# A state-space layer and its feed-forward block on eight cores: idle products tied to the arrival of x, squares shared with VectorE, and a new order of calls

## The chip, the cores and the metric

One Trainium2 chip, one launch on 8 of its cores. The time is the device time of the slowest core in microseconds, the median of several runs. The cores share no result: each works out one chunk of 128 tokens.

## The reference, cut to what matters

```python
# x: (1, 1024, 512) fp32; 128 heads of 64, 8 groups, state 128, chunks of 128 tokens
h    = x * rsqrt(mean(x*x, -1) + 1e-5) * norm_w
proj = h @ in_proj_w.T                      # gate 8192 | hidden 8192, B 1024, C 1024 | dt 128
hBC  = silu(causal_conv(proj[hidden,B,C], taps=4) + conv_b)
dt   = softplus(dt + dt_bias);  A = -exp(A_log)
y    = within-chunk part(C x B, decays, hid*dt) + part of the chunks before + Dp*hid
y    = rms_norm_by_group(y * silu(gate)) * gnorm_w
x    = layernorm(x + (x + y @ out_proj_w.T))
x    = layernorm(x + ffn(x))                # int32 weights, hidden 1376, silu(g)*u
```

## The kernel before, in words

Core n gets x rotated so that its own chunk is the last of eight and the seven before it (zero weight where there are none) carry the state. So each core projects all 1024 tokens onto hidden and B, but only its own 128 onto gate and C, and makes its own 128 rows of the output.

Every fp32 product is made of three passes of fp32r: a high part (a copy of ScalarE) and a low part (raw less high, GpSimd) of each operand, high x high, low x high, high x low.

*The head.* SyncE loads x in four pairs of chunks (`load_x`), tile 0 and the step weights. ScalarE squares each chunk and sums it (`squares`), VectorE turns the sums into means (`mean_squares`), GpSimd takes the power -1/2 (`root_x`), VectorE scales the chunk (`norm_tokens`), TensorE turns it into feature rows (`turn_x`), ScalarE and VectorE write h's high and low part (`norm_hi`, `norm_lo`). `keep_clock` multiplies a matrix of ones by itself for no result. `project_dt` is the step projection, in two halves of 512 tokens; softplus follows on ScalarE, VectorE and GpSimd; `turn_steps` turns the steps, `tables` makes the decays' tables.

*The stream.* 72 tiles of 128 channels (per group one B tile, eight of hidden). The first 12 are projected one by one (`project(k, half)`), the other 60 in pairs, rounds 6 to 35, by a scheme with seven half-size products in place of eight: `product_1` to `product_7`. GpSimd makes the mixed weights (`combine`, `quarters_lo_a/b`; s_lo is the low part of the mixed ones), ScalarE their high parts. In between, ScalarE keeps product 2's result and seeds another bank, VectorE makes two sums: `add_fourth`, for which product 5 waits, and `add_early`, for which product 7 waits. Behind that a tile gets its convolution (ScalarE `first_tap`, VectorE `taps`, ScalarE `silu`) and a `turn` into token rows, and VectorE's `hidden` weights it. Every half group of 8 heads has diagonal products (`within_chunk`), two `prefix` products with C x B of the chunks before, a gate projection (`project_gate`), `turn_y` and `out_proj`; `project_c` comes once a group. `split_out_*` and `gate_*` split the output's and the gate's weights.

*What sets the order.* Each engine has its calls written out one by one; an engine works them off in that order and stands where a call waits for a semaphore. The order is the same on every core. SyncE's loads are one queue, in order, and a load of the stream first waits until its slot is free. GpSimd is the slow partner: a split of 1024 columns, a low part of a weighted tile and a token sum each take over 2 us.

Of the kernel before, what the change touches and what calls it, by code (L numbers as in the profile page):

```python
# [48 lines left out]
F_AHEAD = 5  # L49

# [15 lines left out]
IDLE_START, IDLE_PAIR, IDLE_LAST, IDLE_NORM = 10, 5, 7, 16  # L66
# [65 lines left out]
def build(nc, x, valid, norm_w, in_w, params, dt_bias, a_log, d_heads, out_w, w_ffn, s_ffn, s_down, out):  # L132
    cs_rows = nc.dram_tensor("cs_rows", (HEADS, P), F32).ap()

    with ExitStack() as ctx:  # L135
# [50 lines left out]
        w_c = sb("w_c", [P, K_TILES, P])  # L186
        late = ExitStack()
# [7 lines left out]
        sb("under_wo_raw", [P, 64])  # L195
# [17 lines left out]
        sb("under_cb_hi", [P, 48])  # L213
# [7 lines left out]
        sb("under_y_hi", [P, 64])  # L221
# [58 lines left out]
        xsq_ready = sem("xsq_ready")  # L280
# [177 lines left out]
        def _(sp):  # L458
# [43 lines left out]
            sp.dma_start(dtw_raw, in_w[DT_ROW, :, :]).then_inc(dtw_loaded, 16)  # L502
# [16 lines left out]
            sp.wait_ge(scratch_written, 16)  # L519
            load_cs(0)  # L520
            load_cs(1)


            for t in range(6, 9):
                load_tile(t)
            load_gate(1)
            load_tile(9)
            load_cs(2)

            load_tile(10)  # L530
            load_tile(11)
            load_c(2)
            load_gate(2)

            load_tile(12)
            load_tile(13)
            load_out(1)

            for t in range(14, 17):
                load_tile(t)  # L540
            load_cs(3)
            load_gate(3)
            load_tile(17)
            load_out(2)

            load_tile(18)
            load_tile(19)
            load_c(3)

            load_tile(20)  # L550
            load_tile(21)
            load_gate(4)

            load_tile(22)
            load_cs(4)
            load_tile(23)

            load_tile(24)
            load_out(3)
            load_cs(5)  # L560
            load_tile(25)

            load_tile(26)
            load_gate(5)
            load_tile(27)
            load_out(4)

            load_tile(28)
            load_cs(6)
            load_tile(29)  # L570
            load_c(4)
            load_gate(6)

            load_tile(30)
            load_tile(31)
            load_out(5)

            for t in range(32, 35):
                load_tile(t)
            load_cs(7)  # L580
            load_gate(7)
            load_tile(35)
            load_out(6)

            load_tile(36)
            load_tile(37)
            load_c(5)

            load_tile(38)
            load_tile(39)  # L590
            load_gate(8)

            load_tile(40)
            load_cs(8)
            load_tile(41)

# [20 lines left out]
            for t in range(50, 53):  # L617
                load_tile(t)
# [2830 lines left out]
```

## Time and profile before

| | us |
|---|---|
| median of 3 runs (lowest, highest) | 731.14 (730.9, 732.33) |
| the profiled execution | 731.23 |
| its span (slowest core, core 0) | 729.5 |
| spans of the eight cores | 729.5, 725.3, 728.6, 725.1, 722.8, 726.2, 727.1, 723.8 |
| TensorE busy, share of the span | 707.2, 97% |
| VectorE, ScalarE, GpSimd busy | 566.3, 558.0, 584.3 |

The span runs from the first to the last instruction of a core; the other 1.7 us of the execution lie around it. TensorE's busy time is the sum of matmuls, which overlap; where it is under the length of a stretch, the engine stood. An idle time before a row is put down to the instruction that ended it. Line numbers are those of the code above. PE is TensorE, DVE VectorE, ACT ScalarE, POOL GpSimd, SP SyncE.

### The profile page before, as it was taken

How to read it: one execution, taken by the hardware profiler on the slowest of the kernel's cores; microseconds unless marked ns; L12 is line 12 of the kernel's file. 1: busy time of each engine (PE TensorE's matmuls, PEld its weight loads, DVE VectorE, ACT ScalarE, POOL GpSimd, SP SyncE). 2: the span in 40 equal slices, each digit the busy share in tenths (PEclk: the TensorE clock that was granted, in tenths of full speed). 3: DMA queues.
4: the chain of work that ended last, by engine and by line, in shares of the span. 5: the costliest groups of instructions: out<-in, count | busy, mean ns of one | idle time of the engine just before them, and what ended most of it. 6: DMA issues, size and time to landing. Idle time of an engine off the chain costs nothing. (4 is left out here: it accounts for less than half of the span.)

```text
span 729.5 us, 12002 instructions; the slowest of 8 cores (722.8 to 729.5 us)
## 1 busy us (share of the span) xinstructions
PE 707.2 (97%) x4178; PEld 611.0 (84%) x4178; DVE 566.3 (78%) x901; ACT 558.0 (76%) x888; POOL 584.3 (80%) x416
## 2 busy tenths in 40 slices
PE   6999999999999999999999999999999999999997
PEld 5878888879888788888888888888888888888885
DVE  2597775878878788889877887889878887878743
ACT  4876887879767788888869787798868888779441
POOL 2279999989995899989887899989789899967600
PEclk7999999999999999999999999999999999999999
DMA  8322215051314414151333414241322323313930
GB/s 239 113 68 101 73 39 159 19 174 54 115 31 123 142 55 145 36 181 44 128 67 113 140 52 131 64 147 58 132 87 88 117 86 106 97 59 94 338 118 16
DMA packets 36573, 75.70 MB, mean 104 GB/s; under 512 B 4512, under 2 KB 5024, under 8 KB 36512
## 3 DMA queue, kind: packets, MB, share of 16 engines
q1 hardware_dynamic: 36512, 74.92, 32.5%
q8 instruction: 34, 0.56, 0.3%
q14 instruction: 27, 0.22, 0.1%
HBM read 74.57 MB, written 0.33 MB: 103 GB/s over the span
## 5 line engine op out<-in xcount | busy, mean ns | idle before, releaser
L2084 DVE SCALAR_TENSOR_TENSOR conv<-proj,par,conv 128x1023 f32<-128x1023 f32 (+2 forms) x216 | 275.4, 1281 | 44.5 <-ACT conv L1281 39.2
L785 POOL TENSOR_TENSOR hs_lo<-hs_f,hs_hi 128x896 fp32r<-128x896 f32 x63 | 133.8, 2126 | 27.3 <-DVE decay L2190 15.1
L1281 ACT ACTIVATE conv<-proj,par 128x1024 f32<-128x1024 f32 x72 | 86.7, 1204 | 48.6 <-PE proj L2722 45.7
L2722 PE MATMUL proj<-h_hi,w_hi 128*128 128x512 f32 x240 | 97.1, 404 | 4.5 <-POOL s_lo L741 2.8
L2156 DVE TENSOR_TENSOR hs_f<-turn,weight 128x512 f32<-128x512 f32 (+1 forms) x128 | 73.7, 617 | 28.7 <-PE turn L2842 28.6
L2722 PE MATMUL proj<-h_lo,w_hi 128*128 128x512 f32 x240 | 93.9, 391 | 0.0
L1287 ACT ACTIVATE conv<-conv 128x1024 f32<-128x1024 f32 x72 | 76.0, 1056 | 12.4 <-DVE conv L2084 12.0
L795 POOL TENSOR_TENSOR g_lo<-g_raw,g_hi 128x512 fp32r<-128x512 f32 x64 | 81.6, 1301 | 3.5 <-DVE decay L2190 3.5
L741 POOL TENSOR_TENSOR s_lo<-s_raw,w_hi 128x1024 fp32r<-128x1024 f32 x30 | 72.5, 2415 | 6.5 <-ACT w_hi L1205 6.5
L2722 PE MATMUL proj<-t_hi,w_hi 128*128 128x512 f32 x180 | 74.6, 415 | 0.8 <-ACT proj L1226 0.5
L813 POOL TENSOR_TENSOR wo_lo<-wo_raw,wo_hi 128x512 fp32r<-128x512 f32 x56 | 71.3, 1306 | 0.0
L2722 PE MATMUL proj<-t_hi,s_lo 128*128 128x512 f32 x180 | 70.5, 392 | 0.0
L2722 PE MATMUL proj<-h_hi,w_lo 128*128 128x512 f32 x180 | 70.4, 391 | 0.0
L2722 PE MATMUL proj<-t_lo,w_hi 128*128 128x512 f32 x180 | 70.3, 390 | 0.0
L2842 PE MATMUL turn<-ident,conv 128*128 128x128 f32 x512 | 66.4, 273 | 1.4 <-DVE hid_dt L2162 0.7
L2842 PEld LDWEIGHTS turn<-ident,conv 128*128 128x128 f32 x512 | 58.9, 140 | 10.4 <-ACT conv L1287 2.3
L2676 PE MATMUL misc<-hs_hi,cb_hi 128*128 128x256 f32 x224 | 63.9, 285 | 0.1
L2676 PE MATMUL misc<-hs_lo,cb_hi 128*128 128x256 f32 x224 | 63.3, 283 | 0.0
L2676 PE MATMUL misc<-hs_hi,cb_lo 128*128 128x256 f32 x224 | 63.3, 283 | 0.0
L1316 ACT ACTIVATE hs_hi<-hs_f 128x896 fp32r<-128x896 f32 x64 | 60.5, 946 | 3.5 <-DVE hid_dt L2162 3.5
L737 POOL TENSOR_TENSOR w_lo<-w_raw,w_hi 128x768 fp32r<-128x768 f32 x30 | 55.5, 1848 | 3.8 <-DVE decay L2190 2.3
L2722 PEld LDWEIGHTS proj<-h_hi,w_hi 128*128 128x128 f32 x240 | 45.2, 188 | 14.5 <-issue 4.5
(230 smaller groups left out, 1859.8 us busy)
## 6 DMA issues: line engine op xcount, KB each, us to landing
w_raw<-in_w SPq DMA_DIRECT2D x72, 256.0 KB, 2.9
g_raw<-in_w SPq DMA_DIRECT2D x64, 256.0 KB, 4.0
wo_raw<-out_w SPq DMA_DIRECT2D x56, 256.0 KB, 4.0
f_raw<-w_ffn SPq DMA_DIRECT2D x11, 768.0 KB, 15.5
decay<-cs_rows SPq DMA_DIRECT2D x16, 512.0 KB, 4.4
xs<-x SPq DMA_DIRECT2D x4, 512.0 KB, 10.3
w_c<-in_w SPq DMA_DIRECT2D x8, 256.0 KB, 2.6
s_raw<-out_w SPq DMA_DIRECT2D x4, 256.0 KB, 3.3
```

The source lines that it names most:

```text
L741: nc.gpsimd.tensor_tensor(s_lo[:, j % 2, :], s_raw[:, j % 2, :], w_hi[:, j % 2, 768:].bitcast(F32), ALU.subtract).then_inc(wlo_ready, 1)
L785: nc.gpsimd.tensor_tensor(hs_lo[:, p % 2, :, part], hs_f[:, p % 2, :, part], hs_hi[:, p % 2, :, part].bitcast(F32), ALU.subtract).then_inc ...
L795: nc.gpsimd.tensor_tensor(flat(g_lo[:, q, :, :]), flat(g_raw[:, q, :, :]), flat(g_hi[:, q, :, :]).bitcast(F32), ALU.subtract).then_inc(glo ...
L813: nc.gpsimd.tensor_tensor(lo, out_raw(t)[0], hi.bitcast(F32), ALU.subtract).then_inc(wolo_ready, 1)
L1281: nc.scalar.activation(conv[:, k % CONV_SLOTS, :], proj[bank_of(k)][:, :], ACT.Identity, scale=tap_col(g, ct, TAPS - 1), bias=bias_col(g, ...
L1287: nc.scalar.activation(ct, ct, ACT.Silu).then_inc(silu_ready, 1)
L1316: nc.scalar.activation(hs_hi[:, p % 2, :, part], hs_f[:, p % 2, :, part], ACT.Copy).then_inc(hshi_ready, 1)
L2084: nc.vector.scalar_tensor_tensor(dst[:, back:], src[:, 0:TOKENS - back], tap_col(g, ct, TAPS - 1 - back), dst[:, back:], ALU.mult, ALU.add)\
L2156: nc.vector.tensor_tensor(per_head(hs_f[:, p % 2, c0:c1, m % 2 * P:m % 2 * P + P], True), src, wt, ALU.mult)
L2676: ins = nc.tensor.matmul(out_ap, lhs[a](i), rhs[b](i), start=j == 0, stop=j == len(products) - 1)
L2722: ins = nc.tensor.matmul(dst, (quarter_hi, quarter_lo)[a](j, n, i), tokens[b](i), start=start and i + a + b == 0, stop=i + a == 2, skip_gr ...
L2842: ins = nc.tensor.transpose(dst, chunk, ident[:, :])
```

## The change

1. Head, TensorE: idle products are 10, then 4 after x's pair 0 has landed and 4 after pair 1 (new waits for `x_loaded`), then `turn_x(0)`, a wait for the second mean, 2 products, `turn_x(1)`; before 10, `turn_x(0)`, 5, `turn_x(1)`. It waits for the step weights' low part ahead of `turn_x(2)` instead of ahead of `project_dt(0)`.
2. Head, squares: chunks 1, 5, 7 on VectorE, the others on ScalarE. The doubled residual goes from VectorE to ScalarE. The split of tile 0 follows the third square, the step weights' split follows it; on GpSimd `split_lo(0)` waits until the first four chunks are scaled, `split_lo(1)` until all are.
3. Queue: tile 0 and the step weights ahead of x's pairs 2 and 3.
4. Softplus: ScalarE's three functions of the first half come ahead of the copies of the own chunk, those of the second behind; the two logarithms come behind the first tap of tile 0.
5. All calls behind it on all five queues stand in another order.
6. SBUF: `g_*` and `s_down_b` start 320 bytes later, the `wo_*` and `conv` tiles and `a_tok` 512, C x B, `ecs`, `gate` and `sq` 320, all from `y_hi` on 512.

```diff
-IDLE_START, IDLE_PAIR, IDLE_LAST, IDLE_NORM = 10, 5, 7, 16
+IDLE_START, IDLE_LOADED, IDLE_PAIR, IDLE_LAST, IDLE_NORM = 10, 4, 2, 7, 16
+ACT_SQUARES, DVE_SQUARES = (0, 2, 3, 4, 6), (1, 5, 7)
...
             load_x(1)
             sp.dma_start(norm_w_cols, norm_w).then_inc(norm_loaded, 16)
+            load_tile(0)
+            sp.dma_start(dtw_raw, in_w[DT_ROW, :, :]).then_inc(dtw_loaded, 16)
             load_x(2)
-            load_tile(0)
             load_x(3)
...
-            for i in range(3):
-                squares(i)
+            for c in (0, 2, 3):
+                square(c)
             split_hi(0)
+            act.wait_ge(dtw_loaded, 16)
+            nc.scalar.activation(dtw_hi_part, dtw_raw, ACT.Copy).then_inc(dtw_hi, 1)
             act.wait_ge(norm_loaded, 16)
             for j in range(K_TILES):
                 norm_hi(j)
-            squares(3)
+            square(4)
+            square(6)
+            nc.scalar.activation(acc[:, :], xs[:, PRE, :], ACT.Copy, scale=2.0).then_inc(acc_started, 1)
...
+            def square(c):
+                dve.wait_ge(x_loaded[c // 2], 16)
+                place = DVE_SQUARES.index(c) % 2 * 512
+                nc.vector.scalar_tensor_tensor(e_t[:, place:place + 512], xs[:, c, :], 1.0, xs[:, c, :], ALU.mult, ALU.mult,
+                                               accum_out=sum_sq[:, c:c + 1]).then_inc(xsq_dve, 1)
...
+            square(1)
             for i in range(2):
                 mean_squares(i)
                 norm_tokens(i)
-            mean_squares(2)
             for j in range(K_TILES):
                 norm_lo(j)
+            square(5)
+            mean_squares(2)
+            square(7)
             mean_squares(3)
             norm_tokens(2)
...
+            for i in range(2):
+                pe.wait_ge(x_loaded[i], 16)
+                keep_clock(IDLE_LOADED)
             turn_x(0)
+            pe.wait_ge(xms_ready, 2)
             keep_clock(IDLE_PAIR)
             turn_x(1)
```

How the order moves instructions, at three places. GpSimd behind the step's product (e_t), where its token sums (t_f), tile splits (w_lo), suffix sums (to_end) and gate splits (g_lo) stand. Before:

```order
L716 TENSOR_TENSOR e_t<-e_t,u_t 128x512 x2
L747 TENSOR_TENSOR t_f<-h_hi 128x1024
L700 TENSOR_TENSOR w_lo<-w_raw,w_hi 128x512 x2
L821 TENSOR_TENSOR to_end<-a_tok 128x128
L821 TENSOR_TENSOR to_end<-a_tok,to_end 128x128 x4
L747 TENSOR_TENSOR t_f<-h_lo 128x1024
L795 TENSOR_TENSOR g_lo<-g_raw,g_hi 128x512 x2
```

and in the change:

```order
L689 TENSOR_TENSOR e_t<-e_t,u_t 128x512 x2
L768 TENSOR_TENSOR g_lo<-g_raw,g_hi 128x512 x2
L720 TENSOR_TENSOR t_f<-h_hi 128x1024
L670 TENSOR_TENSOR w_lo<-w_raw,w_hi 128x512 x2
L794 TENSOR_TENSOR to_end<-a_tok 128x128
L794 TENSOR_TENSOR to_end<-a_tok,to_end 128x128 x4
L720 TENSOR_TENSOR t_f<-h_lo 128x1024
```

Two gate splits moved ahead of the first token sum.

VectorE in round 12, from `add_fourth` (proj1<-proj0,s5) to `add_early` (proj0<-proj0,s5); decay<-decay,cb is `mixes`, hs_f to hid_dt is `hidden`, y<-misc1 a prefix's sums, out_half and acc the output's. Before:

```order
L2215 SCALAR_TENSOR_TENSOR y<-misc1,ecs,y 128x64 x4
L2178 TENSOR_TENSOR proj1<-proj0,s5 128x512
L2239 TENSOR_TENSOR out_half<-out_half,misc0 128x512
L2190 SCALAR_TENSOR_TENSOR decay<-decay,cb 128x1024
L2156 TENSOR_TENSOR hs_f<-turn0,weight 128x4x128
L2156 TENSOR_TENSOR hs_f<-turn1,weight 128x3x128
L2160 TENSOR_TENSOR y<-turn1,d_row 128x128
L2162 TENSOR_TENSOR hid_dt<-turn1,weight 128x128
L2244 SCALAR_TENSOR_TENSOR acc<-out_half,cols,acc 128x512
L2184 TENSOR_TENSOR proj0<-proj0,s5 128x512
```

and in the change:

```order
L2208 SCALAR_TENSOR_TENSOR decay<-decay,cb 128x1024
L2196 TENSOR_TENSOR proj1<-proj0,s5 128x512
L2233 SCALAR_TENSOR_TENSOR y<-misc1,ecs,y 128x64 x4
L2257 TENSOR_TENSOR out_half<-out_half,misc0 128x512
L2262 SCALAR_TENSOR_TENSOR acc<-out_half,cols,acc 128x512
L2202 TENSOR_TENSOR proj0<-proj0,s5 128x512
L2174 TENSOR_TENSOR hs_f<-turn0,weight 128x4x128
```

The mixing moved ahead of the first sum and the weighting behind the second.

TensorE in the same round, the end of product 6 (proj1), the diagonal products (hid_dt, decay) and the start of product 7 (proj0). Before:

```order
L2722 MATMUL proj1<-h_lo,w_hi 128x512
L2722 MATMUL proj1<-h_hi,s_lo 128x512
L2863 MATMUL misc1<-hid_dt,decay 128x64 x8
L2722 MATMUL proj0<-h_hi,w_hi 128x512
L2722 MATMUL proj0<-h_lo,w_hi 128x512
```

and in the change:

```order
L2710 MATMUL proj1<-h_lo,w_hi 128x512
L2710 MATMUL proj1<-h_hi,s_lo 128x512
L2710 MATMUL proj0<-h_hi,w_hi 128x512
L2710 MATMUL proj0<-h_lo,w_hi 128x512
L2710 MATMUL proj0<-h_hi,w_lo 128x512
```

Product 7 now follows product 6 at once, and the diagonal products come behind it; in most rounds the gate projection, the diagonal products or the output projection moved in this way.

## Rows read from the trace of the kernel before

**Rows 1.** The page of the slowest core, its span and TensorE's busy time
```profile
span 729.5 us, 12002 instructions; the slowest of 8 cores (722.8 to 729.5 us)
...
PE 707.2 (97%) x4178; PEld 611.0 (84%) x4178; DVE 566.3 (78%) x901; ACT 558.0 (76%) x888; POOL 584.3 (80%) x416
```

**Rows 2.** Busy us (x instructions) of each engine by stage, granted clock, DMA share, GB/s
```profile
60.00:131.00 71.00, 71.00 (x427) 62.69 (x426) 50.29 (x76) 54.46 (x85) 69.32 (x42) 1.00 0.28 86
131.00:155.00 24.00, 22.61 (x128) 19.17 (x127) 19.31 (x31) 18.28 (x33) 23.20 (x17) 1.00 0.29 96
155.00:665.00 510.00, 504.88 (x2998) 439.18 (x2998) 422.27 (x665) 414.75 (x643) 443.28 (x309) 1.00 0.30 95
```

**Rows 3.** Timeline of core 0: start, length, engine, line, operation [idle before <-releaser]
```profile
9.35 0.85 PE L2695 MATMUL turn<-ident,xs 128*128 128x128 f32 x4 [3.16 <-DVE xs L2044]
...
10.62 2.34 PE L2682 MATMUL proj<-ones 128*128 128x128 f32 x10
11.49 0.63 ACT L1186 ACTIVATE u_t<-xs 128x512 f32<-128x512 f32 x1 [3.80 <-DMA xs<-x]
...
14.38 1.30 PE L2695 MATMUL turn<-ident,xs 128*128 128x128 f32 x4 [1.42 <-DVE xs L2044]
...
16.85 0.80 PE L2676 MATMUL proj<-h_hi,w_hi 128*128 128x512 f32 x1 [0.32 <-POOL w_lo L700]
...
20.43 0.46 PE L2676 MATMUL proj<-h_hi,w_lo 128*128 128x512 f32 x1
...
23.07 0.48 PE L2676 MATMUL proj<-h_hi,w_hi 128*128 128x512 f32 x1
```

**Rows 4.** Window of core 0: TensorE's busy us, granted clock, DMA share, GB/s
```profile
14.00:15.00 1.00, 0.62 (x2) 0.50 0.89 274
```

**Rows 5.** Timeline of core 4, same columns
```profile
12.82 0.50 PE L2676 MATMUL proj<-h_hi,w_hi 128*128 128x512 f32 x1 [1.44 <-POOL w_lo L700]
...
15.06 0.88 DVE L2044 TENSOR_SCALAR xs<-xs,cols 128x512 f32<-128x512 f32 x2
...
16.42 1.65 DVE L2044 TENSOR_SCALAR xs<-xs,cols 128x512 f32<-128x512 f32 x2
```

**Rows 6.** VectorE by line: shapes xcount | busy us, mean ns | idle before <-releaser
```profile
L2074 DVE SCALAR_TENSOR_TENSOR e_t<-u_t,e_t 128x512 f32<-128x512 f32 x2 | 2.4, 1228 | 0.0
...
L2062 DVE TENSOR_SCALAR acc<-xs 128x512 f32<-128x512 f32 x1 | 0.4, 423 | 0.0
```

**Rows 7.** Timeline of core 0, TensorE and GpSimd in the first steps
```profile
39.01 0.50 PE L2676 MATMUL proj<-h_hi,w_hi 128*128 128x512 f32 x1 [1.15 <-DVE conv L2084]
...
41.96 2.40 POOL L747 TENSOR_TENSOR t_f<-h_hi 128x1024 f32<-128x1024 f32 x1 [2.50 <-DVE dt_t L2095]
```

**Rows 8.** Timeline of core 0, TensorE, 131 to 153 us
```profile
133.90 0.47 PE L2722 MATMUL proj<-h_hi,w_hi 128*128 128x512 f32 x1 [0.75 <-POOL s_lo L741]
...
151.76 0.50 PE L2892 MATMUL misc<-wo_hi,y_hi 128*128 128x512 f32 x1 [0.58 <-POOL wo_lo L813]
```

**Rows 9.** Waits, us in total, times, longest: TensorE's from 155 to 665, VectorE's of the span
```profile
PE proj L2722 <- POOL s_lo L741: 2.1, 6, 0.7
PE proj L2722 <- DVE proj L2184: 1.6, 4, 0.7
...
DVE proj L2184 <- PE proj L2722: 5.6, 9, 2.1
```

**Rows 10.** Timeline of core 0 in round 12, VectorE, then TensorE
```profile
247.38 0.70 DVE L2178 TENSOR_TENSOR proj<-proj,s 128x512 f32<-128x512 f32 x1 [1.78 <-PE proj L2722]
...
248.97 2.39 DVE L2190 SCALAR_TENSOR_TENSOR decay<-decay,cb 128x1024 f32<-128x1024 f32 x1 [0.30 <-ACT decay L1336]
...
254.02 0.69 DVE L2184 TENSOR_TENSOR proj<-proj,s 128x512 f32<-128x512 f32 x1
...
252.16 1.89 PE L2863 MATMUL misc<-hid_dt,decay 128*128 128x64 f32 x16
254.76 0.50 PE L2722 MATMUL proj<-h_hi,w_hi 128*128 128x512 f32 x1 [0.71 <-DVE proj L2184]
```

More of the change, by code:

```diff
@@ L1082, in _ @@
             quarters_lo_b(27)
-            for t in range(40, 44):
-                split_out_lo(t)
+            combine(28)
             hidden_lo(45)
             gated(10)
-            combine(28)
+            for n in range(40, 44):
+                split_out_lo(n)
             after_mixes(11)
@@ L1095, in _ @@
             hidden_lo(47)
-            gate_lo(48)
+            gate_lo(49)
+            gate_lo(50)
             quarters_lo_a(29)
             quarters_lo_b(29)
-            for t in range(49, 52):
-                gate_lo(t)
+            combine(30)
+            split_out_lo(44)
+            split_out_lo(45)
+            gated(11)
+            gate_lo(51)
             hidden_lo(48)
-            gated(11)
-            combine(30)
             hidden_lo(49)
@@ L1107, in _ @@
             quarters_lo_b(30)
-            for t in range(44, 48):
-                split_out_lo(t)
+            split_out_lo(46)
+            combine(31)
+            split_out_lo(47)
+            quarters_lo_a(31)
             root(5)
-            combine(31)
             hidden_lo(50)
-            quarters_lo_a(31)
             after_mixes(12)
@@ L1398, in _ @@
             first_tap(0)
+            logarithms()
             reciprocals()
@@ L1452, in _ @@
             split_hi(9)
+            token_hi(0)
+            first_tap(7)
             gate_hi(7)
-            first_tap(7)
+            hidden_hi(3)
+            token_hi(1)
+            token_hi(2)
+            split_hi(10)
+            split_hi(11)
+            spans(1)
+            decays(1)
             silu(6)
             hidden_hi(4)
-            for t in range(0, 3):
-                token_hi(t)
+            split_out_hi(3)
+            first_tap(8)
             c_first_tap(1)
-            split_hi(10)
@@ L1495, in _ @@
-            keep_p5(6)
+            for n in range(4, 7):
+                split_out_hi(n)
+            first_tap(11)
+            cb_high(1)
+            token_hi(3)
+            gate_hi(10)
+            quarters_hi_a(7)
+            seed_late(6)
+            gate_hi(11)
+            silu(10)
+            keep_p5(6)
+            silu(11)
+            split_out_hi(7)
             spans(2)
+            quarters_hi_b(7)
             high_part(1)
+            first_tap(12)
+            first_tap(13)
@@ L1773, in _ @@
             first_tap(44)
-            c_silu(5)
-            hidden_hi(38)
-            split_out_hi(35)
-            gate_silu(9)
-            first_tap(45)
-            gate_hi(40)
-            gate_hi(41)
-            silu(44)
+            first_tap(45)
+            decays(9)
+            quarters_hi_a(24)
+            silu(44)
+            gate_silu(9)
+            hidden_hi(38)
+            seed_late(23)
+            for n in range(40, 43):
+                gate_hi(n)
             keep_p5(23)
-            seed_late(23)
+            hidden_hi(39)
@@ L1837, in _ @@
[L1837 to L1856 removed]
+            quarters_hi_b(27)
@@ L1857, in _ @@
+            first_tap(52)
+            first_tap(53)
+            spans(11)
+            silu(52)
+            quarters_hi_a(28)
+            gate_silu(11)
+            split_out_hi(42)
+            hidden_hi(45)
+            seed_late(27)
+            silu(53)
+            keep_p5(27)
+            decays(11)
+            split_out_hi(43)
+            gate_hi(48)
+            gate_hi(49)
             high_part(10)
+            first_tap(54)
+            quarters_hi_b(28)
+            gate_hi(50)
@@ L2390, in _ @@
             taps(27)
+            mixes(5)
             hidden(23)
@@ L3052, in _ @@
             turn_y(4)
+            turn(25)
             product_6(13)
```

1312 lines of the change are left out of this document (649 added, 663 removed).

## Prediction

> **What bounds the kernel now.** First the page: the cores end between 722.8 and 729.5 us, the kernel's time is the slowest core's, and TensorE is busy 707.2 us of that core's span, so every other engine matters only where it makes TensorE wait [rows 1]. The windows by stage say where it waits [rows 2]: nowhere from 60 to 131 us, though GpSimd is busy 69.3 of 71.0 us there; 1.4 us from 131 to 155 (24.00 less 22.61); 5.1 us in the long middle from 155 to 665. The matmuls of all this stay the same in number and shape (only the idle products in the head grow from 15 to 20), so what can be won is these waits and the head, and what can be lost is new waits. The profiled execution is the one to sum against: 731.23 us, of which 729.5 are the span; the median of the three runs is 731.14, so I treat the two as one. A measurement of this kernel can tell about 0.2% (1.5 us) from no change.
>
> **The head.** Core 0's timeline [rows 3]: ScalarE waits 3.80 us for x's second pair of chunks, which lands shortly before 11.49. TensorE turns the first pair at 9.35 after 3.2 idle us, multiplies ones at 10.62, has nothing for 1.4 us until the second pair at 14.38, starts the projection at 16.85 and the step projection at 23.07. The clock rows [rows 4] show the price: granted 0.50 (the 1.2 GHz level) at 14 to 15 us. The eight matmuls from 16.85 to 20.43 took 3.58 us, 0.45 from start to start, where those at 2.4 GHz take 0.23: 1.7 us lost on this core.
> (1) The idle products are now ten, four when pair 0 has landed, four when pair 1 has landed, then the turn of pair 0, two more, and the turn of pair 1. TensorE issues in order, so the turn of pair 0 waits for pair 1's landing. On a core with late x (core 0) the clock has fallen by 11.4; four products (eight records at the 0.23 us of rows 3, ten in 2.34) take 1.9 us, the turns of pair 0 1.3 to 1.9, two products 0.9, and the turn of pair 1 comes near 15.9 instead of 14.38: 1.5 us lost. Against it, the engine is then busy without a break from 11.5, so the projection runs mostly at 2.4 GHz: 1.7 us won, of which I count 1.5. On the other cores, whose pair 1 comes 2 to 3 us behind pair 0, the clock has no long gap to fall in.
> (2) Tile 0 and the step weights stand ahead of x's second half on the queue, and three of ScalarE's squares are gone from ahead of the split of tile 0 (0.63 us each in rows 3). Core 4 shows what that is for [rows 5]: TensorE stands 1.44 us before the projection at 12.82, waiting for tile 0's low part. VectorE's low parts of h bound the rest, so of the 1.44 us I count 0.5 to 1.0 us.
> (3) The squares of chunks 5 and 7 now run on VectorE between the last low part and the scaling of the second half, one behind the other, and TensorE waits for that scaling. The trace has no such square on VectorE. Nearest rows: 0.70 us for 512 columns with one operand in PSUM [rows 10], 1.23 us for a scalar-tensor-tensor with both in SBUF while GpSimd works [rows 6]. Two of them: 1.4 to 2.5 us. Off that path go the doubled residual (0.42 us [rows 6], now ScalarE's) and 0.8 us of the last scaling, which takes 1.65 us for two chunks beside GpSimd's split of the step weights and 0.88 alone [rows 5], because that split now comes earlier. Net 0.2 to 1.3 us lost; I take 0.6, near the lower end, as GpSimd has only its small roots to do just then.
> The Trainium skill (SBUF, Who interferes with whom) says that a VectorE instruction with two SBUF inputs contends with a GpSimd instruction that reads SBUF; by it the squares are 1.23 us as in the contended row whenever a root runs, and the head is 0.7 us worse than my sum.
> Half the steps' first functions now stand ahead of the copies of the own chunk on ScalarE, but the second half bounds the chain, so 0. Head in all: (1) 0, (2) -0.9, (3) +0.6: **-0.3 us** on the slowest core, between -2.5 (core 0's 1.7 us of slow clock and half of its waits) and +1.5.
>
> **First steps to first tables.** TensorE waits 1.15 us at 39.01 for the taps of tile 0 [rows 7]. ScalarE now does that tile's first tap ahead of the logarithms and their table, so this wait goes; but the logarithms come 1.2 us later, and the turn of the steps, which waits for them, gets it. VectorE's sums by token stand behind the second tile's taps as before, and the tables behind them. 0 us, between -1 and +1.
>
> **The stretch where GpSimd is full.** GpSimd idles 2.50 us before its first token sum at 41.96 [rows 7], then hardly at all until TensorE waits for it: 0.75 us at 133.90 for the first mixed weights and 0.58 at 151.76 for the low output weights [rows 8]. The change puts two gate splits (1.27 us each) into that 2.50 us, and calls the prefix of pair 3 behind the first two products, 2.5 us of TensorE's work later. Each wait costs its idle time and about 0.16 us in which the stopped pipeline fills (0.50 us for the matmul at 151.76 where 0.39 is usual, and its start late by as much). With a third small one at 146.06: 0.9 + 0.7 + 0.3 = **-1.9 us**, all of them, since GpSimd gains 2.5.
>
> **The middle.** Of the 5.1 us from 155 to 665, 2.1 are six waits for s_lo and 1.6 four waits for VectorE's second sum [rows 9]; with the refill of 14 waits some 7 us are lost. The clearest is product 7 of round 12, at 254.76 [rows 10]: VectorE ends the first sum at 248.08, then adds the output half, mixes the decays (2.39), weights a tile and adds the group sum, and only at 254.02, 5.9 us later, makes the sum that product 7 waits for. In the new order the mixing stands ahead and the weighting behind, and one prefix comes in: I estimate half, 3 us. But product 7 is called sooner by the 1.89 us of the diagonal products [rows 10], which now stand behind it: at 252.2, with the sum ready at 251.8. In this way the four waits for VectorE mostly go (1.6 + 0.6), and I let a third of the other 4.8 go: -2.2 - 1.6. For every block moved from between products 6 and 7 the cover of the second sum shrinks from about 3.3 to 1.37 us (six matmuls of 0.228), so new short waits come; I put 1.5 us for them. **-2.3 us**, between -6 (all go) and +6 (rival 2).
> SBUF places: the C x B tiles, gate and others move by 320 or 512 bytes. No row times an address; all that I have is that the shapes' means stay close within a line, so I take 0, and bound it by 0.2% of the busy time of rows 1, 1.4 us either way. The loads follow the calls in the new order, on the one queue; none of TensorE's waits in rows 8 and 9 ends on a transfer, so 0, and +1 if one comes late. The tail keeps its order on TensorE: 0.
>
> Sum: 731.2 - 0.3 - 1.9 - 2.3 = **726.7 us**.
>
> **Rivals.**
> 1. *All waits go* and the head gives 2 us on the slowest core: 731.2 - 2 - 1.9 - 5 = 722.3. For it: the waits are the same on every core. Against it: product 7's cover shrinks, and nothing in the rows says that no new wait comes.
> 2. *Product 7 waits for VectorE* (slower). VectorE waited for TensorE ahead of the second sum in 9 of 30 rounds [rows 9]; in the other 21 the sum stood queued behind other work. In round 12 it ended at 254.7, 2.5 us behind the end of product 6 at 252.16 [rows 10]. Today the block in between covers most of it; now only VectorE's new order does. If 0.4 us stay in each of the 21, +8.4: 731.2 - 2.2 + 8.4 - 2.2 = 735. It decides from 4.5 us in all on, 0.2 us a round.
> 3. *Old waits traded for new ones*: 731 +/- 1.4, the change is a reshuffle of 7 us of waits on an engine that is 97% busy.
> 4. *The clock falls inside the step projection*: TensorE idles about 1.4 us before the second half's turns, if the squares are slow. Then 24 matmuls at 0.43 instead of 0.23: +4.8 on that core, 731.2 + 4.8 - 4.5 = 731.5. Core 0's clock was low behind a gap of 1.4 us.
> The Trainium skill (TensorE: Matmul & The Clock Gate, PE-mode transpose) says that transposes don't count as busy in the way matmuls do; by it the turns beside which idle products were cut don't help to hold the clock, and rival 4's 731.5 us would be the time. The trace can't tell: core 0's transposes at 21 to 23 us ran at 2.4 GHz, straight behind matmuls.
>
> **Chances.** Forecast 0.45 (724.5 to 729.5); rival 1 0.13; rival 2 0.15; rival 3 0.17; rival 4 0.10. Faster than 729.7: 0.45 + 0.13 + 0.06 of the last two = 0.64. Same: 0.15. Slower than 732.6: 0.21. The range runs from 723.0 to 733.0: it leaves out half of rival 1 and most of rival 2.
>
> **What would show it.** Right: step projection on the slowest core at 22 to 23.5 us; TensorE's wait at 39 gone and one of about 1 us before the turn of the steps; no wait for s_lo or wo_lo before 155; fewer than four waits for the second sum in the middle; idle time of TensorE from 155 to 665 near 3 us. Wrong: waits of product 7 for VectorE summing over 4 us, a granted clock of 0.5 during the step projection, or new waits for ScalarE.

## The result and the profile after

The changed kernel takes 0.9955 of the time before, 95% interval 0.994 to 0.997; against the 731.14 us shown that is 727.8 us (726.8 to 728.9). The profiled execution took 726.58 us, its slowest core 724.2, the eight cores 720.2 to 724.2 (before: [rows 1]). In 11 of the 16 executions behind this ratio two to six cores showed a granted clock of 0.983 to 0.986 and ended at 727 to 730 us, which set the time to 729.8 to 731.8 us, while in the five others (725.4 to 727.1 us, 0.991 of the time before) every core stood at 0.992 or more; the profiled one is of these five, so all that follows explains them, and what slowed the cores in the eleven is in no kept trace and stays open. The page of the slowest core:

```profile
span 724.2 us, 12022 instructions; the slowest of 8 cores (720.2 to 724.2 us)
...
PE 702.1 (97%) x4188; PEld 609.8 (84%) x4188; DVE 565.5 (78%) x906; ACT 557.7 (77%) x883; POOL 594.8 (82%) x416
```

The windows by stage, columns as in [rows 2]:

```profile
24.00:60.00 36.00, 33.02 (x153) 26.53 (x152) 24.60 (x25) 25.86 (x42) 23.16 (x18) 0.95 0.17 46
60.00:131.00 71.00, 70.54 (x418) 61.78 (x417) 52.57 (x82) 55.38 (x82) 66.66 (x39) 1.00 0.29 92
131.00:155.00 24.00, 24.00 (x153) 21.43 (x152) 19.52 (x31) 19.21 (x36) 23.69 (x19) 1.00 0.29 88
155.00:665.00 510.00, 504.57 (x3024) 441.35 (x3023) 424.13 (x670) 422.07 (x651) 457.44 (x312) 1.00 0.32 98
```

From 131 to 155 us TensorE no longer stands (1.39 us before). Ahead of 60 us it now stands 3 us and the clock is 0.95. In the long middle it stands 5.4 us where it stood 5.1, and yet it gets through 3024 matmuls in that window where it was 2998. So the middle is faster without fewer waits.

To see this in one account I took, on each of the eight cores, the distance from each matmul's start to the next, from the first step product to the end. The sum is the time. Each distance is split into a fixed base (227 ns for 512 columns, 116 for 256, 109 for a turn, and so on), *waits* (over 104 ns above the base, refill included), *half clock* (512 columns at 0.43 us) and *pace* (all smaller deviations). Means of eight cores, us; "step" is where the step projection's first product with s_lo starts:

```
                            step  waits to 60  -131  -155  -665  tail | all waits  half clock  pace  | end
before                      20.93      1.90    0.43  1.50  7.72  3.68 |   15.23       0.53     13.64 | 726.06
changed                     20.77      3.83    0.47  0.00  8.42  3.06 |   15.79       1.11      8.47 | 721.91
changed, old places (e1)    20.94      3.89    0.39  0.00  7.27  3.16 |   14.71       0.90     11.53 | 723.84
before, new places (e2)     20.62      1.91    0.60  1.70  9.49  3.88 |   17.59       0.35     11.41 | 725.73
```

The base is 675.8 in each. The mean core is 4.15 us faster: pace gives 5.2 and the head 0.2, while waits take 0.6 and half clock 0.6. Each line is one execution. Where x lands differs from one to the next, and the column "step" lies between 20.1 and 21.1 us in all the kernels here, so a few tenths in the last column say little.

**The head.** Core 4's timeline, to hold against [rows 5]:

```profile
11.65 0.50 PE L2664 MATMUL proj<-h_hi,w_hi 128*128 128x512 f32 x1 [0.36 <-POOL w_lo L670]
...
14.10 0.68 DVE L2047 SCALAR_TENSOR_TENSOR e_t<-xs 128x512 f32<-128x512 f32 x1
...
14.89 0.17 DVE L2056 TENSOR_SCALAR cols<-cols 128x2 f32<-128x2 f32 x1
14.97 0.68 DVE L2047 SCALAR_TENSOR_TENSOR e_t<-xs 128x512 f32<-128x512 f32 x1
15.14 2.01 POOL L666 TENSOR_TENSOR cols<-cols 128x2 f32<-128x2 f32 x2 [2.29 <-DVE cols L2056]
...
16.23 1.91 DVE L2061 TENSOR_SCALAR xs<-xs,cols 128x512 f32<-128x512 f32 x4 [0.27 <-POOL cols L666]
...
16.82 1.22 PE L2683 MATMUL turn<-ident,xs 128*128 128x128 f32 x4 [1.74 <-issue]
17.84 1.06 PE L2683 MATMUL misc<-ident,xs 128*128 128x128 f32 x4
```

The projection of tile 0 starts 1.2 us sooner (x's second pair landed at 7.0 us in both). But pair 2's mean, which was long done when the low parts ended, now comes at 14.89, its root behind it, and the scaling at 16.23 instead of 15.06. TensorE stands 1.74 us and then turns at half pace (1.06 us for four where 0.60 is the full pace). On core 0 the fall comes in the turns themselves:

```profile
8.96 0.63 ACT L1181 ACTIVATE u_t<-xs 128x512 f32<-128x512 f32 x1 [2.40 <-DMA xs<-x]
...
18.77 0.90 PE L2683 MATMUL turn<-ident,xs 128*128 128x128 f32 x4 [1.75 <-issue]
...
20.71 1.06 PE L2683 MATMUL misc<-ident,xs 128*128 128x128 f32 x4
...
22.42 0.63 PE L2664 MATMUL proj<-h_hi,s_lo 128*128 128x512 f32 x1
```

and in its windows there (columns as in [rows 2]) the granted clock, the last number but two, falls to 0.50, the 1.2 GHz level:

```profile
19.00:20.00 1.00, 0.95 (x9) 0.86 (x8) 0.86 (x3) 0.00 (x0) 0.10 (x1) 1.00 1.04 367
20.00:21.00 1.00, 1.00 (x7) 0.86 (x6) 0.09 (x1) 0.47 (x1) 0.83 (x1) 0.67 0.94 299
...
22.00:23.00 1.00, 1.00 (x4) 0.81 (x3) 1.00 (x2) 1.00 (x3) 0.00 (x0) 0.50 0.84 295
```

The first row shows where this core's 1.2 us come from (step projection at 22.42, before at 23.62): x's second pair lands at 8.9 us, where it landed at 11.4 in the kernel before ([rows 3], ScalarE at 11.49), and no call that the change moved stands ahead of that transfer. Counted from this landing the step projection starts 13.5 us behind on core 0, 12.2 before, and in the mean of the eight cores 13.0, 12.9 before.

**The turn of the steps.** Core 0, for [rows 7]:

```profile
37.25 0.50 PE L2664 MATMUL proj<-h_hi,w_hi 128*128 128x512 f32 x1
...
43.24 1.40 PE L2759 MATMUL turn<-ident,dt_t 128*128 128x128 f32 x8 [2.98 <-DVE dt_t L2113]
...
44.87 0.63 PE L2664 MATMUL proj<-h_lo,w_hi 128*128 128x512 f32 x1
```

The wait for the taps at 39 is gone, one of 2.98 stands before the turn, and seven 512-column matmuls behind it run at half clock.

**Mixed weights of round 6.** GpSimd, for the first row of [rows 8]; the splits of the gate and the output that stood ahead are behind it now:

```profile
126.47 2.43 POOL L714 TENSOR_TENSOR s_lo<-s_raw,w_hi 128x1024 fp32r<-128x1024 f32 x1
```

**The middle.** The waits from 155 to 665, for [rows 9]:

```profile
DVE proj L2202 <- PE proj L2710: 18.2, 14, 3.8
DVE proj L2196 <- PE proj L2710: 10.9, 14, 1.7
...
PE proj L2710 <- DVE proj L2202: 1.8, 2, 1.5
PE proj L2710 <- ACT proj L1221: 1.4, 4, 0.5
```

VectorE is now early at its two sums (at the second it waits for TensorE 14 times in this stretch, before 8), and round 12 is cured: its second sum starts at 249.32 and ends at 250.02, 0.5 us ahead of product 7. But one round stands out, 21, on the timeline of core 0:

```profile
405.01 0.70 DVE L2196 TENSOR_TENSOR proj<-proj,s 128x512 f32<-128x512 f32 x1 [0.68 <-PE proj L2710]
405.62 2.07 DVE L2262 SCALAR_TENSOR_TENSOR acc<-out_half,cols,acc 128x512 f32<-128x512 f32 x1
407.61 3.15 DVE L2208 SCALAR_TENSOR_TENSOR decay<-decay,cb 128x1024 f32<-128x1024 f32 x1
410.68 0.68 DVE L2202 TENSOR_TENSOR proj<-proj,s 128x512 f32<-128x512 f32 x1
...
407.09 2.59 POOL L758 TENSOR_TENSOR hs_lo<-hs_f,hs_hi 128x896 fp32r<-128x896 f32 x1
...
411.42 0.50 PE L2710 MATMUL proj<-h_hi,w_hi 128*128 128x512 f32 x1 [1.48 <-DVE proj L2202]
```

The group sum takes 2.07 us here and 0.83 in round 12 of the same run, the mixing 3.15 here and 1.66 there. What stands beside them is GpSimd: a low part of a weighted tile starts at 407.09, half a microsecond ahead of the mixing. Of the 128 mixings on the eight cores the 40 with nothing of GpSimd beside them all take 1.21 to 1.23 us; the longest beside GpSimd takes 3.16.

### The profile page after: what moved, and what is told of

Its sections match the earlier page's. It is cut to its first block, busy times and chain, and to the rows that moved or that the text cites. A ratio compares the mean times of both kernels' runs of the same rounds, so it can differ in the third digit from the quotient of the medians.

```text
span 724.2 us, 12022 instructions; the slowest of 8 cores (720.2 to 724.2 us)
## 1 busy us (share of the span) xinstructions
PE 702.1 (97%) x4188; PEld 609.8 (84%) x4188; DVE 565.5 (78%) x906; ACT 557.7 (77%) x883; POOL 594.8 (82%) x416
## 4 chain that ended last, share of the span: by engine, by line
PE 71%; DVE 11%; issue 8%; ACT 4%; POOL 4%; DMA 1%; DVEq 0%; POOLq 0%; SPq 0%; ACTq 0%
PE proj L2710 35%; PE misc L2664 13%; PE turn L2830 6%; DVE conv L2102 6%; PE proj L2664 5%; PE turn L2828 2%; PE misc L2880 2%; PE misc L2882 2%; PE misc L2881 2%; PE misc L2851 2%; POOL hs_lo L758 1%; ACT conv L1285 1%; DMA xs<-x 1%; PE misc L2859 1%; POOL w_lo L670 1%
## 5 line engine op out<-in xcount | busy, mean ns | idle before, releaser
L758 POOL TENSOR_TENSOR hs_lo<-hs_f,hs_hi 128x896 fp32r<-128x896 f32 x63 | 138.6, 2209 | 19.7 <-ACT hs_hi L1320 12.7
L768 POOL TENSOR_TENSOR g_lo<-g_raw,g_hi 128x512 fp32r<-128x512 f32 x64 | 84.4, 1330 | 6.8 <-DVE decay L2208 4.2
L786 POOL TENSOR_TENSOR wo_lo<-wo_raw,wo_hi 128x512 fp32r<-128x512 f32 x56 | 73.7, 1335 | 4.1 <-ACT wo_hi L1399 4.0
L2710 PEld LDWEIGHTS proj<-h_hi,w_hi 128*128 128x128 f32 x240 | 45.1, 188 | 11.8 <-DVE proj L2202 3.1
```

The source lines that it names most:

```text
L758: nc.gpsimd.tensor_tensor(hs_lo[:, p % 2, :, part], hs_f[:, p % 2, :, part], hs_hi[:, p % 2, :, part].bitcast(F32), ALU.subtract).then_inc ...
L768: nc.gpsimd.tensor_tensor(flat(g_lo[:, q, :, :]), flat(g_raw[:, q, :, :]), flat(g_hi[:, q, :, :]).bitcast(F32), ALU.subtract).then_inc(glo ...
L786: nc.gpsimd.tensor_tensor(lo, out_raw(t)[0], hi.bitcast(F32), ALU.subtract).then_inc(wolo_ready, 1)
L2710: ins = nc.tensor.matmul(dst, (quarter_hi, quarter_lo)[a](j, n, i), tokens[b](i), start=start and i + a + b == 0, stop=i + a == 2, skip_gr ...
```

## The experiments

All ratios are against the kernel before, run beside. Its own median was 731.83 for e1 to e4, 733.99 for e5 to e8, 732.26 for e9 to e11 and 732.63 for e12, so between variants of different groups, and between a variant and the changed kernel's 0.9955, I read the account of the traces (mean end of the eight cores) first.

**SBUF places, taken back and done alone.** e1 is the changed kernel with the lines below undone, e2 the kernel before with them done.

```diff
+        sb("under_s_down_b", [P, 80])
-        sb("under_wo_raw", [P, 64])
+        sb("under_wo_raw", [P, 112])
-        sb("under_cb_hi", [P, 48])
-        sb("under_y_hi", [P, 64])
+        sb("under_y_hi", [P, 112])
```

> The changed kernel with the SBUF places of before (g_* and C x B at 0 instead of 64 bytes modulo 128). Theory P (the places make the 256-column products of C x B and gate quicker, 120 to 116-118 ns from start to start, some 1000 of them): these products are back at 120 ns, and the span is 2.5 to 3.5 us above the changed kernel's 724.2. Rival O (the new order alone brings the middle's gain): pace and span as in the changed kernel within 1 us.

> The kernel before with only the SBUF places changed. Theory P: the C x B and gate products take 116 to 118 ns instead of 120, all engines' calls as before, 2.5 to 3.5 us faster (ratio 0.995 to 0.997). Rival O: 0, ratio 0.999 to 1.001.

Measured: e1 0.9936 (0.9912 to 0.996), mean end 723.84; e2 0.9986 (0.997 to 1.0001), 725.73. The lines of C x B's product and its weight load, by shape (columns as in [rows 6]), of the kernel before:

```profile
L2676 PE MATMUL misc<-hs_hi,cb_lo 128*128 128x256 f32 x224 | 63.3, 283 | 0.0
...
L2676 PEld LDWEIGHTS misc<-hs_hi,cb_lo 128*128 128x128 f32 x224 | 42.7, 191 | 0.0
```

and of e2:

```profile
L2676 PE MATMUL misc<-hs_hi,cb_lo 128*128 128x256 f32 x224 | 62.7, 280 | 0.0
...
L2676 PEld LDWEIGHTS misc<-hs_hi,cb_lo 128*128 128x128 f32 x224 | 42.1, 188 | 0.0
```

A difference of 3 ns in the mean, and from start to start the median falls from 120 ns to 117 (C x B) and 118 (gate), in both orders. Over the 672 C x B and 384 gate products of a core that is about the fall of pace: 2.2 us in e2 against before, 3.1 in changed against e1. Theory P's mechanism holds. Its price for the time does not: in e2 the waits grew by 2.4 us (15.23 to 17.59), and 0.3 us of the mean is left; that TensorE comes sooner to partners that are no sooner is my reading of it, not shown by a run. Over the executions behind its ratio the mean core is 0.7 us earlier in e2 than in the kernel before, and the ratio's interval reaches 1. In the new order the same places cost 1.1 us of new waits and leave 1.9. Rival O holds in part: everything but the places also lowers pace, by 2.1 (13.64 to 11.53). One part of this I could count on core 0: a 512-column product behind a turn or a diagonal product has its second matmul some 314 ns behind the first instead of 227, and this happens 8 to 15 times less often in e1 than before, by how closely one bounds the 314: 0.7 to 1.3 us. The rest is spread over differences of 1 to 9 ns.

**The step's turn.** In the changed kernel, the second half of tile 2 ahead of it (e3), or the logarithms back ahead of the first tap (e5):

```diff
             project(2, 0)
-            turn_steps()
             project(2, 1)
+            turn_steps()
```

> The changed kernel with the second half of tile 2 projected ahead of the turn of the steps, where TensorE stood 2.98 us and then worked about 2 us long at 1.2 GHz. Theory: the 2.7 us of products fill the wait, and the span falls by 3 to 4.5 us. Rival: the tables behind are late or tile 3 waits for VectorE's taps instead, and under 1 us is left.

```diff
-            first_tap(0)
             logarithms()
+            first_tap(0)
             reciprocals()
```

> The changed kernel with the two logarithms and their table back ahead of the first tap of tile 0. Theory (the 2.98 us at the turn of the steps come from the logarithms standing 1.2 us later and from TensorE having no other wait ahead of it): the wait at the turn goes, one of 1.0 to 1.5 us for the taps of tile 0 comes back, no half clock behind it, from the step projection to the turn 18.3 us as in the kernel before instead of 20.2; 1.5 to 2.5 us faster than the changed kernel. Rival (the taps are now later by as much, since ScalarE's first tap waits): the sum of both waits stays at 3 us or more.

e3: 0.9929 (0.9905 to 0.9953), mean end 723.43, 1.5 us above the changed kernel's. The rival named the right mechanism, and the loss was larger than it said. TensorE's waits on core 4:

```profile
41.21 1.26 PE L2759 MATMUL turn<-ident,dt_t 128*128 128x128 f32 x8 [0.31 <-DVE dt_t L2113]
45.65 0.78 PE L2664 MATMUL proj<-h_hi,w_hi 128*128 128x512 f32 x1 [3.18 <-DVE conv L2102]
```

The wait went from the turn to tile 3, which wants VectorE's taps of tile 1, and these stand behind the steps' sums. e5: 0.988 (0.9856 to 0.9904), TensorE on core 0:

```profile
37.26 0.50 PE L2664 MATMUL proj<-h_hi,w_hi 128*128 128x512 f32 x1 [1.47 <-DVE conv L2102]
41.71 1.26 PE L2759 MATMUL turn<-ident,dt_t 128*128 128x128 f32 x8 [1.42 <-DVE dt_t L2113]
46.20 0.47 PE L2664 MATMUL proj<-h_hi,w_hi 128*128 128x512 f32 x1 [0.49 <-DVE conv L2102]
```

Here both were half right: the sum of the waits stays (3.83 to 3.99), as the rival said, but split into three of at most 1.5 us none of them brings the clock down behind it, on any core: half clock falls from 1.11 to 0.25 us in the mean. But the theory's 1.5 to 2.5 us did not come. The end of the mean core did not fall (721.82), as its step projections began 0.3 us later and 0.3 us of waits came in the middle.

**The head.** Squares of chunks 4 and 5 and their mean ahead of h's parts (e4); the same and eight idle products between the second turn and the projection (e6):

```diff
             nc.scalar.activation(dtw_hi_part, dtw_raw, ACT.Copy).then_inc(dtw_hi, 1)
+            square(4)
...
+            square(5)
+            mean_squares(2)
             for j in range(K_TILES):
                 norm_lo(j)
```

> The changed kernel with the squares of chunks 4 and 5 and their mean ahead of the high and low parts of h's first half. Theory (TensorE's 1.75 us before the third turn, and its slow clock behind it, come from the third mean standing behind the low parts): this wait falls to 0.6 us or less, the step projection starts 1.0 to 2.3 us sooner on every core, at 2.4 GHz. Rival (the chain is bound elsewhere, by x's landing or the roots): the step projection starts within 0.4 us of where it does in the changed kernel.

> The run with early squares, and eight idle products between the turn of x's second pair and the projection of tile 0. Theory (with early squares the projection's start is 0.9 us later, the clock falls in that gap, and its 12 matmuls at 0.43 us then hold up the third turn): the projection runs at 0.23 us a matmul, the step projection starts 11.5 to 12.3 us behind the landing of x's second pair on all cores, where it was 13.5 to 14.5 with early squares alone and 12.5 to 14.0 in the changed kernel. Rival: the idle products only delay the projection and the clock falls all the same: 13 us or more.

e4: 0.9911 (0.9878 to 0.9943), e6: 0.9881 (0.9856 to 0.9906). Behind the landing of x's second pair the step projection starts 13.0 us (mean of eight cores, 12.5 to 14.0) in the changed kernel, 13.5 in e4 and 12.9 in e6. In e4 the wait before the third turn did go on seven of eight cores, but ScalarE's and VectorE's parts of h come later: from x's landing, the projection of tile 0 starts 0.6 us later in the mean. Part of that is VectorE's square of chunk 5, which now stands beside GpSimd's split of tile 0. On core 6 it starts just behind the split and takes 1.79 us:

```profile
11.28 1.27 POOL L670 TENSOR_TENSOR w_lo<-w_raw,w_hi 128x512 fp32r<-128x512 f32 x1 [1.00 <-DVE xs L2061]
...
11.31 1.79 DVE L2047 SCALAR_TENSOR_TENSOR e_t<-xs 128x512 f32<-128x512 f32 x1
```

On core 4 the square comes first, at 10.64, and takes 0.69 us, while the split, from 10.77 on, takes 1.69. On core 1

```profile
13.70 0.47 PE L2664 MATMUL proj<-h_hi,w_hi 128*128 128x512 f32 x1 [1.37 <-ACT h_hi L1226]
15.05 0.50 PE L2664 MATMUL proj<-h_lo,w_hi 128*128 128x512 f32 x1 [0.89 <-DVE h_lo L2067]
...
16.35 0.63 PE L2664 MATMUL proj<-h_hi,w_lo 128*128 128x512 f32 x1
```

two waits (1.37 and 0.89 us) are followed by half pace inside the projection; the granted clock is 0.50 from 16 to 17 us, 1.00 from 14 to 15. In e6 the projection, the turns and the step projection run at full pace on all eight cores, so the idle products did hold the clock; the half clock left in e6 (0.92 us in the mean) stands behind the turn of the steps, on six cores. But the projection of tile 0 starts 6.1 us behind x's landing instead of 4.7, the third turn still waits 0.2 to 0.5 us, and the step projection comes 11.8 to 13.5 us behind the landing, where the theory had 11.5 to 12.3. Both theories on this chain were too hopeful, and all that e4 and e6 gain on the changed kernel's mean end is under 0.1 us.

**GpSimd's order.** The first token sum ahead of the first two gate splits again (e7), and the low parts of round 6's mixed weights behind three gate splits and one output split again (e9):

```diff
+            token_sums(0)
             gate_lo(0)
             gate_lo(1)
-            token_sums(0)
```

> The changed kernel with the first token sum back ahead of the first two gate splits on GpSimd. Theory (the two splits fill GpSimd's idle time at 42 us, and the waits at 134, 146 and 152 us went for it): GpSimd works off everything 2 to 2.5 us later until 150 us, and TensorE's waits for s_lo, g_lo or wo_lo between 131 and 155 us come back with 0.9 to 1.9 us in all. Rival (these waits went by the places of the calls on TensorE): nothing comes back before 155 us.

```diff
             after_mixes(1)
+            hidden_lo(7)
+            gate_lo(8)
+            gate_lo(9)
             quarters_lo_a(6)
+            gate_lo(10)
+            split_out_lo(4)
             quarters_lo_b(6)
-            hidden_lo(7)
-            for n in range(4, 7):
+            for n in range(5, 7):
...
-            gate_lo(8)
...
-            gate_lo(9)
...
-            gate_lo(10)
```

> The changed kernel with GpSimd's low parts of the mixed weights of round 6 back where the kernel before has them: behind three gate splits and one output split. Theory (the wait for s_lo at 133.9 us went since these four splits, 1.3 us each, now stand behind it, and not by the two gate splits at 42 us, as the run with gates later has shown): s_lo of round 6 is ready 4 to 5 us later, near the first use, and a wait for GpSimd of 0.3 to 1.5 us comes back between 128 and 140 us. Rival (product 3 is late enough in the new order on TensorE): no wait comes back.

e7: 0.9907 (0.9884 to 0.993). Nothing came back between 131 and 155 us (0.00 on all cores), so my theory was wrong. GpSimd makes up for it at 70 us, where in the changed kernel it stands 3.4 us anyway (2.6 in e7):

```profile
70.28 2.14 POOL L758 TENSOR_TENSOR hs_lo<-hs_f,hs_hi 128x896 fp32r<-128x896 f32 x1 [3.41 <-ACT hs_hi L1320]
```

What e7 costs lies at 47 us (2.93 us for a tile's low part, waits to 60 us 4.57 for 3.83), 1.0 us in the mean. e9: 1.0029 (1.001 to 1.0048), mean end 730.10, 8 us above the changed kernel. GpSimd and TensorE on core 0:

```profile
132.10 1.27 POOL L768 TENSOR_TENSOR g_lo<-g_raw,g_hi 128x512 fp32r<-128x512 f32 x1
133.33 1.27 POOL L786 TENSOR_TENSOR wo_lo<-wo_raw,wo_hi 128x512 fp32r<-128x512 f32 x1
134.56 2.34 POOL L714 TENSOR_TENSOR s_lo<-s_raw,w_hi 128x1024 fp32r<-128x1024 f32 x1
...
137.05 0.77 PE L2711 MATMUL proj<-h_hi,w_hi 128*128 128x512 f32 x1 [5.76 <-POOL s_lo L714]
```

The direction was right, the size four times too small: 5.76 us of wait, as product 1 follows the diagonal products at once in TensorE's new order, GpSimd also stands 3.2 us before them, and half clock behind it adds 1.6. So GpSimd's old order brings a wait back at this place, and the earlier low parts of round 6 are what keeps it away.

**Round 21.** The group sum behind the second sum:

```diff
             add_fourth(21)
-            add_group(3)
             mixes(8)
             add_early(21)
+            add_group(3)
```

> The changed kernel with VectorE's group sum of the output behind the second sum of round 21 instead of ahead of it. Theory: product 7 of that round waited 1.48 us since group sum (2.07 us) and mixing (3.15 us) stood between both sums; the wait falls to 0.3 us or less and 1.3 to 1.6 us are won. Rival (what is queued behind pays): the wait goes, and the tile weighted next, or a wait for its low part, gives at least 1 us back.

0.9867 (0.9844 to 0.989), mean end 720.67. The wait of product 7 is gone, and 0.6 us of waits in the middle with it (8.42 to 7.81): new ones of 0.53 us for the taps at 413.28 and 0.23 at 418 take most of the rest on core 0. So some 0.9 of the 1.48 us are given back, near the 1 us that the rival had. Its mean step projection also started 0.25 us sooner, by x's landing.

**Weights at 64 bytes.** The next step that theory P invites:

```diff
-        sb("under_w_raw", [P, 48])
+        sb("under_w_raw", [P, 64])
...
-        sb("under_s_down_b", [P, 80])
+        sb("under_s_down_b", [P, 64])
```

> The changed kernel with the weight tiles of the projection (w_*, s_*, w_c) 64 bytes further, all else in its place. Theory P2 (a product is quicker where stationary and moving operand lie at different places modulo 128 bytes, whatever its width): the 512-column products fall from 227 ns to 223 or less from start to start, some 2700 of them: 8 us or more faster. Rival (only the 256-column products, which are bound by the weight load, gain): 227 ns as before, time within 1 us of the changed kernel.

0.9975 (0.9962 to 0.9988), mean end 726.22, 4.3 us above the changed kernel. Neither was right: most 512-column products got slower. Of `h_lo,w_hi` in the changed kernel and then in e10:

```profile
L2710 PE MATMUL proj<-h_lo,w_hi 128*128 128x512 f32 x240 | 93.8, 391 | 0.0
```

```profile
L2710 PE MATMUL proj<-h_lo,w_hi 128*128 128x512 f32 x240 | 94.8, 395 | 0.0
```

From start to start most 512-column products go from 227 ns to between 231 and 236. Pace rises by 6.7 us (8.47 to 15.15), and the waits fall by 1.5, the reverse of e2.

**Both moves together**, and with fourteen idle products between the projection and the third turn:

> The changed kernel with both single moves that helped: the group sum of round 21 behind the second sum, and the logarithms ahead of the first tap. If their gains are independent (the one is a wait at 411 us, the other the clock behind the wait at 43 us), the waits of TensorE sum to 15.2 us, half clock costs under 0.5 us, and the time is 2 to 3 us below the changed kernel's, the best of all here. Rival (one of them only shifts the other's wait): as the better one alone.

```diff
             project(0, 0)
+            for i in range(14):
+                nc.tensor.matmul(proj[1][:, 0:P], ones[:, :], ones[:, :], start=True, stop=True)
             pe.wait_ge(dtw_lo, 1)
```

> The run with both moves, and fourteen idle products (1.5 us at 2.4 GHz) in the 1.75 us that TensorE stands before x's third turn. Theory (the turns and the first step products at 1.2 GHz come from that idle time): third turn at its old place, the step projection 2.2 us behind it on all cores, where it was 2.65 to 4.1 us, no matmul of the step projection at half clock, and on the slowest core 1.0 to 1.5 us less. Rival (transposes don't hold the clock either, so it falls in the turns in spite of the idle products): the step projection still 2.6 us or more behind the third turn on most cores.

e11: 0.9887 (0.9866 to 0.9909), mean end 720.38; waits 15.08 and half clock 0.20 us, as expected for independent gains, but only 1.5 us below the changed kernel in the mean, where 2 to 3 were expected. e12: 0.9879 (0.9838 to 0.992), mean end 720.71. Its core 0:

```profile
14.92 3.29 PE L2894 MATMUL proj<-ones 128*128 128x128 f32 x28
18.04 0.60 PE L2683 MATMUL turn<-ident,xs 128*128 128x128 f32 x4
...
19.71 0.47 PE L2664 MATMUL proj<-h_hi,w_hi 128*128 128x512 f32 x1
...
20.25 0.40 PE L2664 MATMUL proj<-h_hi,s_lo 128*128 128x512 f32 x1
```

The mechanism is as expected: the step projection starts 2.21 us behind the third turn on every core, half clock is 0.03 us, and the turns run at full pace. But a call of `matmul` on ones is two records, so fourteen took 3.1 us and not 1.5, and the turn itself came 1.2 us late; all that was won went there. Half the number was not tried. By mean end e5, e8, e11 and e12 lie 0.1 to 1.5 us below the changed kernel. Their ratios' intervals don't tell them apart from each other, and the distance from 0.9955 says less than it seems, as that number holds executions of 730 us. The two with the new place of the group sum are at 720.4 and 720.7, as e8 alone.

## Why the prediction held, point by point

The predicted 726.7 us is 0.9939 of the time before; measured is 0.9955. The range and the sign held. The reasons held less well than the sum: several terms missed and cancelled. The prediction drew 4.2 of its 4.5 us from waits that go; in the account the waits grow by 0.6 us and half clock by 0.6, and the gain is 5.2 us of pace, which the sum had at nothing. That the number came so near is luck in that measure.

- **Head, -0.3.** The step projection started 0.16 us sooner in the mean and 1.20 on the slowest core, but x's landing did that: counted from it the head won nothing (13.0 us for 12.9), and the slowest core was 1.3 us worse off. Of term (1), the seven or eight matmuls at half clock in tile 0's projection went on cores 0, 1 and 7, and seven came on core 6; its sum for a late x was not put to the test, as x was late on no core. Term (2) was more than said: tile 0's projection starts 4.7 us behind the landing, 6.1 before. In term (3) the squares on VectorE took 0.69 us each, as the row of [rows 10] and not that of [rows 6] had it. What I left out, the step of the head that failed, is the mean of pair 2, which lost its place ahead of the low parts: scaled 1.2 us later on core 4, a wait of 1.73 to 1.76 us before the third turn on seven cores, and half clock behind it on three. This gave back all that term (2) won. Rival 4's mechanism was there, with five matmuls at half clock in the step projection on core 0 and four on core 7, instead of 24. Its evidence was misread: on core 0 of the kernel before the granted clock was 0.50 from 11 to 12 us already, behind the 3.16 idle us that end at 9.35, and so not by the gap of 1.4 us.
- **The squares and GpSimd.** The Trainium skill (SBUF — State Buffer, Who interferes with whom) says that a VectorE instruction with two SBUF inputs contends with a GpSimd instruction that reads SBUF. The traces agree that the two hold each other up, but not that the square must be the one to grow, as the prediction had it: in the changed kernel no square took over 0.70 us and GpSimd's roots grew, two in 2.01 us where one beside an idle VectorE takes 0.70; in e4 a square behind GpSimd's split took 1.79 us.
- **First steps, 0.** This step failed, outside its bound of 1. I let one wait take the place of the other at the same size. The wait at 39 (1.15 us) went, but the one before the turn of the steps is 2.98, and it drew half clock. Waits to 60 us are 1.9 us longer, half clock in all 0.6.
- **GpSimd's full stretch, -1.9.** The size was right (1.50 us of waits to 0.00, on all cores), the cause half wrong: the gate splits at 42 us are not it (e7). The order of the splits around round 6 is (e9), and that I had not read.
- **Middle, -2.3.** The step failed that waits go: they grew from 7.7 to 8.4 us. The four waits for the second sum became two of the same sum (1.6 to 1.8 us idle). Rival 3, old waits traded for new, describes the waits of the middle; rival 2 did not happen, VectorE is mostly early.
- **SBUF places, 0, bounded by 1.4.** The term that was mis-sized: 2.2 to 3.1 us less matmul pace, and in the new order out of the bound. In time they are worth 0.3 us of the mean in the old order, where new waits take most of it back, and 1.9 in the new one. Pace by the order itself, 2.1 us, was in no term.
- **Tail, 0.** Waits 3.68 to 3.06.
- **Signs.** Of the signs of being right came the step projection at 22.4 us, no wait for s_lo or wo_lo before 155 and two waits for the second sum; not the 1 us before the turn of the steps (2.98), nor idle time near 3 us from 155 to 665 (5.4). Two signs of being wrong came: a granted clock of 0.50 during the step projection on core 0, and more waits for ScalarE in the middle, 1.4 us in four where it was 0.5 in two.

So the gain of 4.15 us in the mean is: everything but the places 2.2 (pace -2.1, waits -0.5, half clock +0.4), places 1.9 (pace -3.1, waits +1.1, half clock +0.2).

The Trainium skill (TensorE: Matmul & The Clock Gate, PE-mode transpose) says that transposes don't count as busy in the way matmuls do. Here the traces are divided. On core 0 the clock is granted 1.00 from 19 to 20 us, in the first of the sixteen transposes behind 1.75 idle us, and 0.67 from 20 to 21, where TensorE turned without a break; cores 4 and 7 fell too. But on cores 1, 2, 3 and 5 the same transposes behind the same idle time ran at full pace with the clock at 1.00, and behind 3.1 us of idle products (e12) they did so on all eight. In which share the idle time and the turns brought the clock down where it fell, no run separates.

## What to carry to other kernels

When a matmul stream fills 97% of the span, look at the distance from start to start before looking at waits: 3 ns on a thousand matmuls are 3 us, as much as the longest wait of the changed kernel. Then price such a gain only together with the partners, as the waits grew in both orders when pace fell. Where a wait is moved, look at what it does in one piece: with 3 us in one place half clock cost 1.11 us in the mean, with the same split in three (e5) 0.25. And before a gain in the head is booked, count it from the landing of its input, which no two executions share.

## What was not expected of the hardware

- Moving C x B (stationary) or the gate weights (moving) from 0 to 64 bytes modulo 128 made the 256-column products 2 to 3 ns quicker from start to start (medians 120 to 118 and 117), while the same move of the projection's weights made its 512-column products 4 to 9 ns slower (e10). In e10 the C x B products, whose own tiles had not moved, fell further, to 114 ns. Why the sign differs is open; the rule that 64 modulo 128 is the quicker place is refuted.
- VectorE's mixing of 1024 columns took 1.21 to 1.23 us in the 40 cases with GpSimd idle beside it, and up to 3.16 beside GpSimd's instructions, in one execution. The group sum took 0.83 us in one round and 2.07 in another with GpSimd busy beside both, so it is not enough to ask whether GpSimd works; who starts first is a guess that only the squares of e4 bear out (1.79 us behind the split, 0.69 ahead of it).
- Two roots of two columns took 0.7 us each alone and 1.0 each beside VectorE's squares.
